# One relu and sum in four moved from VectorE to ScalarE and GpSimd in a graph network's dense message step

### Which function is being tuned?

```python
h = x @ W_enc.T + b_enc
for l in range(2):
    m = concat([h[row], h[col]], -1)              # one row per edge, 256 wide
    m = relu(m @ Wm1[l].T + bm1[l])
    m = m @ Wm2[l].T + bm2[l]
    agg = segment_sum(m, col, 6250)
    upd = concat([h, agg], -1) @ Wu[l].T + bu[l]
    h = layer_norm(h + upd, gamma[l], beta[l])
y = h @ W_out.T + b_out
out = layernorm(x + y)
```

### What does the change do?

For units j = 2, 6, 10, 14, 18, 22 of each chunk, ScalarE takes the relu of `t_sum` in place and GpSimd copies (j = 2) or adds it into an accumulator of its own, `d_pool`. VectorE still does the sum with `bt` for every unit, and at the end of the chunk folds both accumulators, two halves each, into `acc`. `t_sum` has three slots in place of two. Rows for gathering have 5 slots in place of 8 (`rows`, `b_win`), `pre` has 3 in place of 4, and the gathers are issued between GpSimd's sums, up to 7 units ahead. The lines that declare the semaphores `relu_ready` and `p_ready` are left out here.

```diff
--- before.py
+++ after.py
@@ -18,9 +18,10 @@
 EPS = 1e-5
 NO_NODE = 1 << 20
 EMPTY = -3.0e38
-ROW_SLOTS = 8
+ROW_SLOTS = 5
 TB_SLOTS = 3
-PRE_SLOTS = 4
+PRE_SLOTS = 3
+T_SLOTS = 3
 AHEAD = 8
 SUM_LAG = 3
 ADD_LAG = 3
@@ -212,8 +213,9 @@
         a_win = sb("a_win", [128, S, PARTS, FEAT], bf16, lay)
         tb = sb("tb", [128, TB_SLOTS, GROUP_S * CHUNK], bf16, lay)
         oh = sb("oh", [128, TB_SLOTS, GROUP_S * CHUNK], bf16, lay)
-        t_sum = sb("t_sum", [FEAT, 2, 2 * CHUNK], fp32, lay)
+        t_sum = sb("t_sum", [FEAT, T_SLOTS, 2 * CHUNK], fp32, lay)
         d_acc = sb("d_acc", [FEAT, 2 * CHUNK], fp32, lay)
+        d_pool = sb("d_pool", [FEAT, 2 * CHUNK], fp32, lay)
         rows = sb("rows", [128, ROW_SLOTS, CAP], fp32, lay)
         lrel_w = sb("lrel_w", [128, 2, BATCH * CAP], bf16, lay)
         oh_t = sb("oh_t", [128, 2, BATCH * CAP], bf16, lay)
...
@@ -332,6 +334,17 @@
 
             c, j = divmod(u, P.units)
             return c * P.groups + j // 2 if u < U and j % 2 == 0 else None
+
+        def on_pool(u):
+
+            c, j, n = unit_of(u)
+            return j % 4 == 2 and n == 2
+
+        pool_units = [sum(on_pool(v) for v in range(u)) for u in range(U + 1)]
+
+        def by_pool(uu):
+
+            return uu // U * pool_units[U] + pool_units[uu % U]
 
         def unit_cols(buf, n, w):
             return buf[:, 0:n * w].rearrange("p (n w) -> p n w", w=w)
@@ -513,7 +526,7 @@
             def dense_layers():
                 for layer in range(LAYERS):
                     tables_kept(layer)
-                    for r in range(R):
+                    def gather(r):
                         n = layer * R + r
                         if n >= ROW_SLOTS:
                             pool.wait_ge(pre_ready, n - ROW_SLOTS + 1)
@@ -523,6 +536,29 @@
                                 in_offset=bass.IndirectOffsetOnAxis(
                                     ap=src_ix[:, r * CAP_TILES + t:r * CAP_TILES + t + 1], axis=0)
                             ).then_inc(rows_in[n % ROW_SLOTS], 16)
+
+                    def add_unit(u):
+                        c, j, n = unit_of(u)
+                        w, uu = P.width(c), layer * U + u
+                        pool.wait_ge(relu_ready, by_pool(uu) + 1)
+                        if j == 2:
+                            if layer or c:
+                                pool.wait_ge(folded, 4 * (layer * NC + c))
+                            pool.tensor_copy(d_pool[:, 0:n * w], t_sum[:, uu % T_SLOTS, 0:n * w]).then_inc(p_ready, 1)
+                        else:
+                            pool.wait_ge(p_ready, by_pool(uu))
+                            pool.tensor_tensor(d_pool[:, 0:n * w], d_pool[:, 0:n * w], t_sum[:, uu % T_SLOTS, 0:n * w], ALU.add
+                                               ).then_inc(p_ready, 1)
+
+                    begun = 0
+                    for u in range(U):
+                        while begun < R and P.tau[begun] <= u + 7 and (begun < ROW_SLOTS or P.tau[begun - ROW_SLOTS] < u):
+                            gather(begun)
+                            begun += 1
+                        if on_pool(u):
+                            add_unit(u)
+                    for r in range(begun, R):
+                        gather(r)
 
             def all_windows():
                 for layer in range(LAYERS):
@@ -914,6 +950,12 @@
                             n = layer * R + P.row_at[u]
                             act.wait_ge(pre_ready, n + 1)
                             go(pre[:, n % PRE_SLOTS, :], pre[:, n % PRE_SLOTS, :], ACT.Relu).then_inc(msg_ready, 1)
+                        if 1 <= u <= U and on_pool(u - 1):
+                            c, j, n = unit_of(u - 1)
+                            uu = layer * U + u - 1
+                            at = t_sum[:, uu % T_SLOTS, 0:n * P.width(c)]
+                            act.wait_ge(t_ready, uu + 1)
+                            go(at, at, ACT.Relu).then_inc(relu_ready, 1)
                         g = group_at(u)
                         if g is not None and g + 2 < NG:
                             hot(g + 2)
@@ -1248,33 +1290,42 @@
                         c, j, n = unit_of(u)
                         w, uu = P.width(c), layer * U + u
                         dve.wait_ge(dense_ready, uu + 1)
-                        if uu >= 2:
-                            dve.wait_ge(d_ready, uu - 1)
+                        if uu >= T_SLOTS:
+                            before = uu - T_SLOTS
+                            if on_pool(before % U):
+                                dve.wait_ge(p_ready, by_pool(before + 1))
+                            else:
+                                dve.wait_ge(d_ready, before + 1 - by_pool(before + 1))
                         if layer and u == 0:
                             dve.wait_ge(bt_kept, 2 * NC)
                         b = 2 * (uu % 2)
-                        V.tensor_tensor(unit_cols(t_sum[:, uu % 2, :], n, w), dense_ps[:, b:b + n, 0:w],
+                        V.tensor_tensor(unit_cols(t_sum[:, uu % T_SLOTS, :], n, w), dense_ps[:, b:b + n, 0:w],
                                         spread_cols(at_chunk(bt, c), n), ALU.add).then_inc(t_ready, 1)
 
                     def relu_add(u):
                         c, j, n = unit_of(u)
                         w, uu = P.width(c), layer * U + u
+                        if on_pool(u):
+                            return
                         dve.wait_ge(t_ready, uu + 1)
+                        done = uu - by_pool(uu)
                         if j == 0:
                             if folds[0]:
                                 dve.wait_ge(folded, folds[0])
-                            V.tensor_scalar(d_acc[:, 0:n * w], t_sum[:, uu % 2, 0:n * w], 0.0, None, ALU.max).then_inc(d_ready, 1)
+                            V.tensor_scalar(d_acc[:, 0:n * w], t_sum[:, uu % T_SLOTS, 0:n * w], 0.0, None, ALU.max).then_inc(d_ready, 1)
                         else:
-                            dve.wait_ge(d_ready, uu)
-                            V.scalar_tensor_tensor(d_acc[:, 0:n * w], t_sum[:, uu % 2, 0:n * w], 0.0, d_acc[:, 0:n * w],
+                            dve.wait_ge(d_ready, done)
+                            V.scalar_tensor_tensor(d_acc[:, 0:n * w], t_sum[:, uu % T_SLOTS, 0:n * w], 0.0, d_acc[:, 0:n * w],
                                                    ALU.max, ALU.add).then_inc(d_ready, 1)
                         if j == P.units - 1:
-                            dve.wait_ge(d_ready, uu + 1)
-                            for half in range(min(2, S)):
-                                folds[0] += 1
-                                change_acc(folded, folds[0])
-                                V.tensor_tensor(at_chunk(acc, c), at_chunk(acc, c), d_acc[:, half * w:(half + 1) * w], ALU.add
-                                                ).then_inc(folded, 1)
+                            dve.wait_ge(d_ready, done + 1)
+                            dve.wait_ge(p_ready, by_pool(uu))
+                            for of in (d_acc, d_pool):
+                                for half in range(2):
+                                    folds[0] += 1
+                                    change_acc(folded, folds[0])
+                                    V.tensor_tensor(at_chunk(acc, c), at_chunk(acc, c), of[:, half * w:(half + 1) * w], ALU.add
+                                                    ).then_inc(folded, 1)
 
                     def with_picked(r):
                         n = layer * R + r
```

More of the change, by code:

```diff
@@ L282, in build @@
         rows_in = [sem(f"rows_in{k}") for k in range(ROW_SLOTS)]
-        apart_ready, oh_ready, dense_ready, t_ready, d_ready, folded = (
-            sem(n) for n in ("apart_ready", "oh_ready", "dense_ready", "t_ready", "d_ready", "folded"))
+        apart_ready, oh_ready, dense_ready, t_ready, d_ready, relu_ready, p_ready, folded = (
+            sem(n) for n in ("apart_ready", "oh_ready", "dense_ready", "t_ready", "d_ready", "relu_ready", "p_ready", "folded"))
         oht_ready, ohe_ready, picked_ready, pre_ready, msg_ready, summed_ready, added = (
```

### Where does the old version spend its time?

How to read it: one execution, slowest core, us unless ns; L and a number is a source line. 1 busy time by engine, 2 the same in 40 slices (tenths; PEclk the granted TensorE clock), 3 DMA queues, 4 the chain that set the end, 5 groups by cost and what they waited for, 6 DMA issues and landing times.

```text
span 2950.4 us, 34453 instructions
## 1 busy us (share of the span) xinstructions
PE 2004.7 (68%) x10998; PEld 1161.4 (39%) x10998; DVE 2549.5 (86%) x3278; ACT 1496.9 (51%) x1312; POOL 1284.0 (44%) x1088
## 2 busy tenths in 40 slices
PE   0038668656877777777777764777777777778776
PEld 0026557543434344433334342434344333334333
DVE  9997888878988999898889884998889889889986
ACT  0001111116766667666666654765666556666653
POOL 0000000017755666565565405765566555556520
PEclk9995555558888888888888886978978878788886
DMA  2002112126455545455444436544444444444421
GB/s 72 0 15 58 43 49 57 34 74 214 148 148 148 159 136 146 128 162 148 136 137 142 121 74 203 169 143 125 127 138 146 136 122 125 123 144 138 137 73 29
DMA packets 259297, 341.43 MB, mean 116 GB/s; under 512 B 158784, under 2 KB 190887, under 8 KB 259111
## 3 DMA queue, kind: packets, MB, share of 16 engines
q1 hardware_dynamic: 124936, 232.52, 25.2%
q0 software_dynamic: 34560, 70.85, 9.2%
q10 hardware_dynamic: 99616, 35.79, 4.6%
HBM read 302.47 MB, written 36.55 MB: 115 GB/s over the span
## 4 chain that ended last, share of the span: by engine, by line
DVE 43%; PE 29%; issue 17%; ACT 5%; ACTq 2%; DVEq 2%; DMA 1%; SPq 0%
DVE d_acc L1269 14%; PE ps L692 10%; DVE t_sum L1256 8%; PE ps L715 6%; DVE pre L1285 5%; PE ps L554 2%; DVE goods L1109 2%; ACT oh L905 2%; PE ps L597 2%; DVE same L1004 2%; DVE same L1005 2%; ACT tb L894 2%; PE ps L589 2%; ACTq L801 1%; DVE oh_p L1118 1%
## 5 line engine op out<-in xcount | busy, mean ns | idle before, releaser
L521 POOL DMA_INDIRECT rows<-a_table,src_ix x1080 | 1279.0, 1184 | 1549.6 <-issue 916.1
L692 PE MATMUL ps<-oh,a_win 128*128 128x508 bf16 (+1 forms) x3822 | 1077.5, 429 | 183.7 <-DVE t_sum L1256 139.3
L1256 DVE TENSOR_TENSOR t_sum<-ps,bt 128x1016 f32<-128x1016 f32 (+3 forms) x650 | 737.2, 1134 | 143.7 <-PE ps L692 123.4
L1269 DVE SCALAR_TENSOR_TENSOR d_acc<-t_sum,d_acc 128x1016 f32<-128x1016 f32 (+1 forms) x624 | 707.2, 1133 | 0.2
L692 PEld LDWEIGHTS ps<-oh,a_win 128*128 128x128 bf16 x3822 | 415.5, 118 | 708.6 <-issue 392.1
L905 ACT ACTIVATE oh<-tb,part 128x2032 bf16<-128x2032 bf16 (+3 forms) x338 | 607.1, 1797 | 23.5 <-issue 13.6
L894 ACT ACTIVATE tb<-tb,part 128x2032 bf16<-128x2032 bf16 (+3 forms) x338 | 606.6, 1796 | 19.5 <-DMA tb<-t_dram 14.9
L715 PE MATMUL ps<-oh_e,pre 128*128 128x42 f32 x2160 | 343.1, 308 | 261.3 <-DVE acc L1297 251.4
L916 ACT ACTIVATE pre<-pre 128x384 f32<-128x384 f32 x360 | 186.9, 519 | 586.8 <-DVE pre L1285 558.4
L715 PEld LDWEIGHTS ps<-oh_e,pre 128*128 128x128 f32 x2160 | 322.3, 221 | 326.4 <-ACT pre L916 263.9
L704 PE MATMUL ps<-b_win,oh_t 128*128 128x128 bf16 x1080 | 134.6, 240 | 160.5 <-DVE pre L1285 134.7
(11 more groups left out here) (148 smaller groups left out, 1598.8 us busy)
## 6 DMA issues: line engine op xcount, KB each, us to landing
tb<-t_dram SPq DMA_DIRECT2D x288, 508.0 KB, 3.8
lrel_w<-lrel_dram SPq DMA_DIRECT2D x90, 384.0 KB
rows<-a_table,src_ix POOLq DMA_INDIRECT x1080
b_win<-b_table SPq DMA_DIRECT2D x360, 31.5 KB
ap_dram<-ab_parts ACTq DMA_DIRECT2D x50, 192.0 KB
a_win<-ap_dram SPq DMA_DIRECT2D x14, 672.0 KB, 14.9
b_table<-ab_parts ACTq DMA_DIRECT2D x100, 84.0 KB
a_table<-ab_full ACTq DMA_DIRECT2D x50, 128.0 KB
```

The lines of the kernel that those rows point to most:

```text
L521: pool.indirect_dma_start(out=rows[:, n % ROW_SLOTS, t * FEAT:(t + 1) * FEAT], out_offset=None, in_=a_table[layer][:, :], in_offset=bass.I ...
L692: last = mm(dense_ps[:, 2 * (uu % 2) + i, 0:w], a_win[:, s, t, :], oh[:, gg % TB_SLOTS, at:at + w], start=(t == 0), stop=(t == PARTS - 1))
L1256: V.tensor_tensor(unit_cols(t_sum[:, uu % 2, :], n, w), dense_ps[:, b:b + n, 0:w], spread_cols(at_chunk(bt, c), n), ALU.add).then_inc(t_re ...
L1269: V.scalar_tensor_tensor(d_acc[:, 0:n * w], t_sum[:, uu % 2, 0:n * w], 0.0, d_acc[:, 0:n * w], ALU.max, ALU.add).then_inc(d_ready, 1)
```

### How long did it take before?

| | TensorE matmul | VectorE | ScalarE | GpSimd |
|---|---|---|---|---|
| busy over the span, us | 2004.7 (68%) | 2549.5 (86%) | 1496.9 (51%) | 1284.0 (44%) |
| busy in 1100 to 1300 us, us | 152.30 | 181.12 | 139.28 | 121.86 |
| busy in 1300 to 1500 us, us | 149.83 | 172.34 | 128.32 | 114.57 |
| busy in 1500 to 1700 us, us | 147.21 | 176.29 | 130.40 | 106.87 |
| busy in 2000 to 2200 us, us | 152.12 | 179.96 | 126.36 | 118.17 |

### What happened to the run time?

New time over old: 1.041, so slower.

The changed kernel took 3062.78 us (median of 4 runs, 3059.34 to 3067.68) against 2942.53 us for the old one beside it: a ratio of 1.041, with a 95% interval of 1.039 to 1.043. It is slower by 120 us, outside the range. The profiled execution had a span of 3061.4 us and a mean granted TensorE clock of 0.778 (before 0.789).

What follows compares the result with a forecast made beforehand. VectorE was taken as nearest to a bound, coupled to TensorE. Its 145 us less work, minus 40 us for GpSimd traffic, left 105 us; TensorE and norms keep about a quarter, leaving some 80 us: 2865 us, range 2815 to 2920 us.

Steps and rivals of the forecast that it cites:

- VectorE is the nearest to a bound, and about three quarters of what it is spared reach the end: In the two layers: VectorE busy 172 to 181 of 200 us; TensorE and norm chains keep about a quarter of 105 us.
- Net 145 us less work for VectorE: On VectorE: 156 units moved away, about 179 us, against 52 added fold sums, some 35 us; net about 145 us less.
- ScalarE has 165 us and GpSimd about 350 us of new work: 156 relus on ScalarE, 165 us in all; GpSimd's sums at 2.3 us each, about 350 us, into idle time.
- Three slots of `t_sum` give about 10 us for the detour: A third slot of `t_sum` gives about three units, some 10 us, for ScalarE and GpSimd, so VectorE seldom stalls.
- Traffic of GpSimd beside VectorE: 40 us allowed: GpSimd's operand traffic may stretch VectorE's two-input operations; 40 us allowed against the gain.
- The fewer slots for rows do no harm: Five gather slots still hold nine units' worth of rows, so they should not stall VectorE often.
- The strongest way to the slower side: GpSimd's sum over 4 us, or VectorE held up about 1 us each: 156 us lost, about 2960 us; slower 0.10.

### Why was the prediction wrong?

The forecast was 2865 us, faster; measured were 3062.8 us, slower by 4.1%. The main cause is GpSimd's sum, which keeps a slot of `t_sum` from VectorE too long and holds up VectorE's own instructions: with the sum alone left out, and everything else of the change kept, the kernel took 2861.2 us, 0.970 of the old time, against 1.041 with it. Run by run the change comes apart like this (ratios to the old kernel, each run timed beside it):

| what is in the kernel | ratio | step |
|---|---|---|
| old kernel | 1 | |
| new slots and order of gathers, VectorE does every unit | 0.991 | -0.9% |
| VectorE leaves one unit in four out, nobody does it, second accumulator folded | 0.962 | -2.9% |
| ScalarE takes its relus | 0.970 | +0.9% |
| GpSimd works about as long as at its sum, but only writes, and the slot is free after ScalarE's relu | 0.987 | +1.6% |
| GpSimd sums, with both inputs from `d_pool`, and the slot is free after the relu | 1.011 | +2.4% |
| GpSimd's sum reads `t_sum`, and the slot is free only after it: the change | 1.041 | +3.0% |

A step's size holds for this order of steps. In the changed kernel itself, for one, VectorE doesn't stand before the fold as it did in the run where GpSimd only wrote; there its lateness shows as waits for the slot.

Point by point:

- **VectorE is the nearest to a bound, and about three quarters of what it is spared reach the end.** Nearly right. With one unit in four undone by anyone, VectorE was busy 130 us less than with the slots alone, and the kernel took 2.9% (86 us) less, two thirds.
- **Net 145 us less work for VectorE, from the counts and durations of the rows.** About right, with some luck. With GpSimd's sum left out, VectorE was busy 2403.3 us against 2549.5 us, 146 us less; but 20 us of that came with the new slots alone (2529.7 us), so the units moved away gave 126 us. In the profile most of VectorE's instructions begin about 0.08 us before the one in front has ended, so leaving out one of 1.207 us frees an estimated 1.12 us.
- **ScalarE has 165 us and GpSimd about 350 us of new work, which fit into their idle time.** The sizes were right (155 us, and 2.43 us for a full sum against 2.3 us). "Fits into idle time" was the wrong test. ScalarE's relus cost 26 us, since they stand in one list with the one-hots and the norms. Work of GpSimd's length at that point, away from and behind its gathers, cost 46 us: in the run where it only wrote, VectorE stood 42.0 us before the fold at the ends of chunks, up to 9.18 us at a time.
- **Three slots of `t_sum` give about 10 us for the detour, so VectorE won't stall often.** This step failed by most: freeing the slot after the relu took away 3.0%, 88 us, some of which may be the shorter sum of that run (1.88 us). The detour was counted as the two instructions, 1.1 + 2.3 us. From a unit's being ready to the free slot it took 8.4 us at the median of the 156 units, and 8.5 us in a case read from the timeline: 5.1 us until ScalarE's list came to the relu, behind two passes of 1.97 us and another relu, then 1.0 us, then 2.3 us. And the 10 us were three units at the mean rate, while in that case, in which one of the units in between was of half width, VectorE was back at the slot, and free to write it, 6.8 us after it had begun to fill it (1493.59 to 1500.4). VectorE waited 152.3 us for GpSimd. With the relu one tick earlier in ScalarE's list, and nothing else altered, the detour's median fell to 4.5 us, the waits for the sum fell from 144.1 to 63.7 us and the ratio from 1.041 to 1.014.
- **Traffic of GpSimd beside VectorE: 40 us allowed.** Right that it costs, at half its size. It isn't a slowing in proportion: a two-input instruction of VectorE's that begins while GpSimd's sum runs ends 1.07 to 1.09 us after that sum, as if it did next to nothing before, so that one of 1.21 us becomes one of up to 3.75 us. Where VectorE's began first it was held up in 2 cases of 41, and GpSimd's took longer instead. 74 us of VectorE's busy time are this. With GpSimd writing for the same time instead of reading, the instruction was back at 1.210 us, and that step is worth 72 us. The Trainium skill (SBUF — State Buffer, "SBUF: two separate sides") calls the pair of ports that the two engines share an exclusive lock for the whole instruction, says that it goes to whichever of the two starts first, and says that a VectorE instruction with two SBUF inputs meets it only against a GpSimd one that reads SBUF. The traces agree: the end 1.07 to 1.09 us after GpSimd's, the 39 of 41 instructions that began first and weren't held up, and 1.210 us beside pure writes. The same sentence of the Trainium skill has VectorE's two-port modes meet the lock against any GpSimd instruction, which would fit the bf16 one-hot with one input, 657 ns on average beside pure writes against 612 ns; its mode isn't shown by a run. The traces agree also in that the sum with PSUM and one SBUF operand stayed at 1.203 us.
- **The fewer slots for rows do no harm.** Right, and the whole rearrangement of slots was a gain of 0.9% that wasn't in the sum; the traces point to the third slot of `t_sum`.
- **The strongest way to the slower side: over 4 us for a sum, or VectorE held up by 1 us each time, 2960 us.** The right place and too small. Between GpSimd's hold on its instructions and its lateness VectorE lost 74 us of stretched instructions and 152.3 us of waits, 1.45 us for each of the 156 units.

The sum of the corrected terms: -0.9 -2.9 +0.9 +1.6 +2.4 +3.0 = +4.1%.

### What carries over to other kernels?

When a step in a ring of buffers moves to other engines, count how long it holds its slot from "ready" to "free", with the place of each new instruction in its engine's list in front of it, and set it against the fastest return of the producer, not its mean rate; a first fix is the order of the list (here 2.7% of the time by one tick). An instruction of GpSimd that reads SBUF costs VectorE, for a two-input instruction that begins while it runs, about the rest of GpSimd's duration, and one that VectorE began first costs GpSimd the rest of VectorE's: here, moving 1.2 us off VectorE by a 2.3 us sum on GpSimd gave back half of the busy time saved before any wait was counted. Where an engine that also issues gathers takes over work that a later step waits for, look at where that work stands among the gathers; putting it ahead of them is the thing to try, which no run here did.

### What did the runs show of the hardware?

- A VectorE instruction held up by GpSimd shows in the profile as a longer busy time and not as idle time: 1.75 us on average for the 83 two-input instructions that overlapped GpSimd's work, 1.207 us for the 321 that didn't. Looking only at waits misses it.
- Who is held up goes by who began first in the profile, with few exceptions. Of the 83, 41 began before GpSimd's instruction and 39 of these took their usual 1.20 to 1.21 us, while GpSimd's sum stretched from 2.34 to up to 3.34 us. The two others began 0.03 and 0.32 us ahead and were held up all the same: the 3.75 us instruction began at 2264.63, GpSimd's sum at 2264.95, and it ended 1.09 us after that sum.
- GpSimd's sum of 1016 fp32 columns took 2.34 us at the median, against 1.207 us on VectorE, a factor of 1.94. The Trainium skill (GPSIMD Engine Reference, "3.1 Elementwise — side-by-side cycle accounting") has 1.96 for 2048 columns, which agrees. A sum with both inputs from the same tile took 1.88 us at the median, a copy 1.03 us where nothing held it up, and a memset 0.94 us at the median.
- VectorE's instructions overlap in the profile where none has to wait for the one in front: with three slots of `t_sum`, 151 of 165 sums with `bt` began 0.09 us (the median) before the relu-and-sum in front had ended, with two slots none did, and most began 0.10 us after. Busy time counts an overlapped stretch once. The overlaps grew by 29 us and the durations by 10 us, and so busy time fell by 20 us (2549.5 to 2529.7 us) with instructions no shorter (1.213 against 1.207 us for the two-input sum).
- What stays open: how the 0.9% of the new slots and gather order divides, since no run has the third slot of `t_sum` alone.
